# A gated attention and feed-forward block: the multiplication Z of slot 1 ahead of the ratios, the last low part between output halves, and a rearranged head

**Profile.** The page is one execution under the profiler, slowest core; times in us unless marked ns, Lnnn a source line. Parts: engine busy times, 40 slices in busy tenths (PEclk is TensorE's granted clock), DMA queues, the critical chain, the costliest instruction groups (busy, mean ns, idle before and its releaser), DMA issues.

```text
span 122.9 us, 3025 instructions
## 1 busy us (share of the span) xinstructions
PE 114.9 (94%) x932; PEld 94.0 (77%) x932; DVE 98.3 (80%) x354; ACT 96.5 (79%) x215; POOL 87.0 (71%) x106
## 2 busy tenths in 40 slices
PE   6999899999979999999999999999999999999740
PEld 2377779797858978897789878897889788978730
DVE  0886899789895999399969999699969892997782
ACT  0629999987977799979879797979978896777440
POOL 5586468958786898829992999569982689089080
PEclk9999999999999999999999999999999999999999
DMA  3953530007012501232012500220022103000202
GB/s 102 298 131 117 160 112 24 0 1 174 27 34 85 162 21 27 86 115 80 0 40 87 179 3 21 86 99 16 21 86 78 35 4 103 5 21 3 88 0 88
DMA packets 12546, 8.65 MB, mean 70 GB/s; under 512 B 2193, under 2 KB 10898, under 8 KB 12530
## 3 DMA queue, kind: packets, MB, share of 16 engines
q1 hardware_dynamic: 11008, 7.26, 19.9%
q10 hardware_dynamic: 1522, 1.20, 3.7%
HBM read 5.36 MB, written 2.11 MB: 61 GB/s over the span
## 4 chain that ended last, share of the span: by engine, by line
PE 73%; ACT 12%; issue 5%; DVE 4%; POOL 2%; ACTq 1%; DVEq 0%; POOLq 0%
PE ps L1220 9%; PE ps L1183 9%; PE ps L1152 6%; PE ps L1162 5%; PE ps L1119 5%; PE ps L1044 5%; PE ps L1206 4%; PE ps L1089 4%; PE ps L1144 4%; PE ps L1174 3%; PE ps L1092 3%; PE ps L1090 3%; PE ps L1196 3%; PE ps L1085 3%; PE ps L1130 2%
## 5 line engine op out<-in xcount | busy, mean ns | idle before, releaser
L314 POOL TENSOR_TENSOR rstd<-var,mhalf 128x8 f32<-128x8 f32 x7 | 13.6, 1939 | 11.2 <-DVE var L511 11.2
L598 DVE TENSOR_TENSOR gated<-ps,g 128x256 f32<-128x256 f32 x32 | 11.3, 416 | 11.2 <-PE ps L1196 11.2
L1183 PEld LDWEIGHTS ps<-a,v 128*128 128x128 f32 x128 | 15.4, 192 | 0.9 <-issue 0.4
L1220 PE MATMUL ps<-wo,gated 128*128 128x128 f32 x128 | 15.8, 277 | 0.0
L1183 PE MATMUL ps<-a,v 128*128 128x128 f32 x128 | 15.8, 276 | 0.0
L1220 PEld LDWEIGHTS ps<-wo,gated 128*128 128x128 f32 x128 | 15.0, 192 | 0.7 <-issue 0.5
L385 POOL TENSOR_TENSOR rest<-ffn,xb 128x512 f32<-128x512 f32 x7 | 8.9, 1275 | 7.6 <-DVE ffn L606 6.0
L846 ACT ACTIVATE v<-ps 128x512 f32<-128x512 f32 x16 | 8.8, 590 | 4.7 <-PE ps L1131 4.4
L362 POOL TENSOR_TENSOR lqs<-qb,lqs 32x512 fp32r<-32x512 f32 x8 | 10.1, 1263 | 2.6 <-DVE xa L526 2.0
L576 DVE STREAM_TRANSPOSE lk<-ps 32x128 f32<-32x128 f32 x32 | 10.3, 321 | 1.0
L1162 PEld LDWEIGHTS ps<-w,xr 128*128 128x128 f32 x64 | 8.3, 191 | 3.4 <-issue 3.2
(11 more groups left out here) (116 smaller groups left out, 318.3 us busy)
## 6 DMA issues: line engine op xcount, KB each, us to landing
X<-in_x SPq DMA_DIRECT2D x7, 256.0 KB, 4.4
Q<-ratio_rows SPq DMA_DIRECT2D x7, 256.0 KB, 3.4
out_y<-Y SPq DMA_DIRECT2D x7, 256.0 KB, 2.3
lqs<-lqs ACTq DMA_DIRECT2D x8, 64.0 KB, 2.4
ratio_rows<-qT SPq DMA_DIRECT2D x28, 0.5 KB
kvs<-kvs SPq DMA_DIRECT2D x7, 64.0 KB, 2.0
w<-in_weights SPq DMA_DIRECT2D x1, 320.0 KB, 9.4
w<-in_weights SPq DMA_DIRECT2D x1, 288.0 KB, 3.4
```

The costliest lines, as they stand in the source:

```text
L314: pool.tensor_tensor(rstd[n % 2][:], var[n % 2][:], mhalf[:], ALU.pow).then_inc(rstd_ready, 1)
L598: dve.tensor_tensor(gated[:, c, at], p_att[:, c, at], g[u % 2][:, c, at], ALU.mult).then_inc(gated_ready, 1)
L1183: pe.matmul(p_att[:, c, tile(t)], v[:, t, c * P:(c + 1) * P], a2[:, t, :], start=(t == 0), stop=False, skip_group_check=True)
L1220: last = pe.matmul(dst, gated[:, c, tile(t)], wo[:, c, :], start=False, stop=(c == EC - 1), skip_group_check=True)
```

**Timings so far.**

| what | value |
|---|---|
| median of three runs | 125.19 us |
| the profiled execution's own time | 124.77 us |
| its span in the profile | 122.9 us |
| busy: TensorE, VectorE, ScalarE, GpSimd | 94%, 80%, 79%, 71% of the span |
| chain of work that ended last: TensorE, ScalarE, issue, VectorE, GpSimd | 73%, 12%, 5%, 4%, 2% |
| TensorE idle before the heads product (L1119) of slot 1, until Z of L351 | 0.76 us |
| granted TensorE clock, whole span | 0.998 |

**Computes.**

```python
xn = layernorm(x)                                   # no weights
y = ln(xn, ln1_w, ln1_b)                            # attention branch
qk = silu(y @ Wqk.T + bqk); v = silu(y @ Wv.T + bv); gate = silu(y @ Wg.T + bg)
heads = qk[..., None, :] * gamma + beta             # 4 heads of 32, each rotated (rope)
qq, lq, qk_, lk = map(rope, heads)
quad_out = relu(qq @ qk_.T / 64 + pos_bias) ** 2 @ v  # in groups of 64 tokens
lin_out  = lq @ (lk.T @ v / 256)                    # over the sequence of 256
attn = ln(gate * (quad_out + lin_out) @ Wo.T + bo, ln2_w, ln2_b)
x_prev = shift xn by one token                      # feed-forward branch
xr, xk = mu_r * xn + (1 - mu_r) * x_prev, mu_k * xn + (1 - mu_k) * x_prev
ffn = sigmoid(xr @ W_r.T) * (relu(xk @ W_k.T) ** 2 @ W_v.T)
out = x + attn + ffn
```

**Change tried.** It has five edits. The constant products at the start are 10 instead of 13, and one more is put behind the column products. The tiles of unit 0 are normalised ahead of `wide_columns`, which makes the wide copy of the bias column for `row_product`. In slot 1 the multiplication that makes Z (`rotary_inputs(2)`) goes ahead of `half_ratios(3)` and `ratios(3)`. In the last slot `low_kv` stands between the two halves of `output`, which till now all came before it.

```diff
-WARM = 13
+WARM = 10
...
                     shifts(3)
+                    rotary_inputs(2)
                     half_ratios(3)
                     ratios(3)
-                    rotary_inputs(2)
                     steps(2)
...
-            def output(u):
+            def output(u, tiles=range(NT)):
...
-                for t in range(NT):
+                for t in tiles:
                     normalized(u, t)
...
             first_variances()
+            normalize(0)
             wide_columns()
-            normalize(0)
             split_weights()
...
                     out_scale(u - 1)
-                    output(u - 1)
+                    output(u - 1, range(0, HT))
                     low_kv(u)
+                    output(u - 1, range(HT, NT))
...
             warm_up()
             column_products()
+            keep_warm(1, (0,))
             pe.wait_ge(ident_loaded, 16)
             transposes(0)
```

**Predicted.** From slot 2 on TensorE's nearly gapless stream bounds the kernel, so only its waits in head, slot 1 and last slot count: 0.35 + 0.6 + 0.6 = 1.55 us off 125.19 gives 123.6 us, range 122.8 to 124.8.

**After the run.** The kernel now needs 1.1% less time.

The changed kernel took 123.59 us, the median of four runs, against 124.92 us for four runs of the kernel before. The ratio to the kernel before was 0.9888, with a 95% interval of 0.984 to 0.9936, so it was 1.1% faster. A second session timed the same two kernels again, with 12 and 17 runs, and gave 0.9927 (0.9896 to 0.9958), so 0.7%. The two intervals overlap, and the second is the better measurement, since it has more runs. Seven of 22 executions of the changed kernel and of its variant with VectorE's old order took 126.3 to 126.9 us (one in the first session, five in the second, whose median of 124.22 counts them), while none of 56 of the kernel before did; the ratios leave them out, and why they come is open.

A forecast was written before the change was run, and what follows sets the result against it.

The forecast's parts named there:

- 0.35 in the head: Head: fewer constant products let transposes end up to 0.7 us earlier; VectorE's work in order leaves 0.35 us.
- 0.6 in slot 1: Slot 1: Z moves ahead of two small ratio operations, closing its 0.63 us gap behind the shift; 0.6 us off.
- 0.6 in the last slot: Last slot: with half the output behind it, the low part ends about 0.6 us earlier; 0.6 us off.
- The later ratio: Slot 1: ratio some 1.3 us later delays VectorE's flip and statistics to about 37.6, when gating is due; nothing taken off.
- The clock: Head: thinner start delays TensorE's upper pace, doubling about 2.3 us of work; some 126.3 us; slower by over 1%: 0.05.
- within 1%: Whole kernel: outcome of a time within 1% of before, chance 0.30, against 0.65 for faster by over 1%.

**Why the prediction was right.**

The prediction was 123.6 us (122.8 to 124.8), from a sum of 1.55 us: 0.35 in the head, 0.6 in slot 1, 0.6 in the last slot, taken off a time before of 125.19 us. The kernel took 123.59 us. The three places and what TensorE waits for in each were right. The close hit is partly luck, as two errors cancel. The 125.19 us was the median of three runs and high: later sessions of 35 and 17 runs of the kernel before had medians of 124.32 and 124.50. And the sum was too large: with more runs the change was worth 0.73% (0.4 to 1.0), some 0.9 us and not 1.55.

- **Main cause.** TensorE's stream waited in three separate places, and the change shortened all three. In the first pair of traces it gave 0.57 us in the head (less where TensorE's pace rises early), 0.42 for Z in slot 1 (the wait fell from 0.76 to 0.33 us) and 0.52 for the low part in the last slot (0.75 to 0.23 us). In between, TensorE has almost no gap, so the gains reached the last slot: 0.99 us ahead at slot 1, still 0.94 ahead at the last scores. Timed one at a time, the head edits gave 0.13%, Z first 0.23% and the split output 0.35%; all together gave 0.73%. Of the three alone only the split output is clear of noise in the time (0.09 to 0.62%); for Z first the trace with this edit alone shows the 0.42 us and that it reached the last slot.
- **Slot 1: the mis-sized term.** The prediction took the 0.63 us between the end of the shift and the start of Z as removed. It said "0.6 us comes off the chain"; measured was 0.42. GpSimd started whatever stood behind the shift 0.41 us after the shift's own start: before it was the first small ratio operation, after it is Z (33.92 and 34.33). Only the rest, from that operation's start to Z's, could go, and the profile before had it, 34.90 to 35.32, 0.42 us:

```profile
34.49 0.20 POOL L321 TENSOR_TENSOR shift<-minus,rstd 128x4 f32<-128x4 f32 x1
...
34.90 0.20 POOL L330 TENSOR_TENSOR q_half<-rstd,var 128x4 f32<-128x4 f32 x1 [0.21 <-issue]
...
35.17 0.20 POOL L337 TENSOR_TENSOR q<-q_half,rstd 128x4 f32<-128x4 f32 x1
35.32 1.27 POOL L351 TENSOR_TENSOR Z<-s,cst 64x512 f32<-64x512 f32 x1
```

The Trainium skill, "Perfetto Trace Analysis", section "GPSIMD Engine Instruction", says to time instructions of this engine by the spacing of their starts and not by the reported span. This case agrees: 0.83 us from start to start before and 0.41 after give the 0.42.

- **The later ratio.** That the delayed flip of the ratio and the statistics behind it would cost nothing was right: VectorE waited 0.85 us for the ratio and was still ready 0.18 us before the gating.
- **Last slot.** The prediction said 0.6 us, half of the 1.13 us that four output tiles take VectorE; measured was 0.52. The low part started 1.15 us after the first tile before and 0.65 after, so two tiles still stand ahead of it and 0.50 us went. With only this edit it was 0.64, and TensorE's wait fell to the same 0.23 us. The 0.23 us that is left lies between VectorE's last write of the low part and TensorE's start, 0.25 us after the change and 0.26 before.
- **Head.** The prediction said that the tiles would bind in place of the constant products, that the transposes would end up to 0.7 us earlier, and that VectorE's low part behind them would leave 0.35 us. In the first pair of traces ScalarE's high part started 0.71 us earlier and the first scores 0.57. But this gain is not a fixed number. With the head edits alone the kernel was 0.13% faster (the interval reaches 0), its fastest run was as fast as the fastest before, and only the slow end (124.5 to 125.2 us) went away. The 13 constant products took 4.42, 4.86, 5.30 and 5.59 us in four executions, since TensorE's pace rises (from 0.43 to 0.22 us for a product) at another moment in each. Early, the old head loses nothing (2.53 us from the last tile to the first activation); late, it loses 0.6 to 0.7 (3.25). With 10 constant products it takes 2.66 to 2.68 in every trace. As predicted, VectorE's order is what limits it then: in the four traces with the tiles ahead of the wide copy the low part starts 1.3 us after the last tile, and TensorE waits about 0.23 us for it.
- **What the prediction left out.** The load of the position bias, which the first scores need, landed 9.0 to 10.8 us after its issue in the eight traces. In one of them, with the last slot alone changed, it held the first scores back until 14.54 us, later than the 14.37 of the kernel before, though the work ahead of them had run 0.30 us earlier. It bounds what a shorter head can give, and may be part of why the head alone gave so little; no run separates it.
- **The clock.** The strongest way to the other side, that a thinner start would delay TensorE's upper pace at a cost of 2.3 us, did not happen: the projections ran at 0.23 us for 512 columns in every trace, with 10 products as with 13. It was right to see that the constant products run at the lower pace; the prediction missed that the end of it moves by more than a microsecond from one execution to the next. The Trainium skill, "TensorE: Matmul & The Clock Gate", Part 1, says that the number of slow matmuls at the start varies between runs of one kernel. The traces agree, with the four durations above.
- **How likely a gain over 1% was.** 0.65 was too bold. Two of the first four runs of the kernel before fell at its slow end (125.19 and 125.26), where 35 later runs had a median of 124.32. With more runs the gain is 0.7%, nearer to "within 1%".

What stays open: what each head edit gives by itself. With the wide copy ahead of the tiles again the kernel stood at 0.9901, with 13 constant products again at 0.9939, against 0.9927 with neither, and all three intervals overlap. The traces show that normalising the tiles first has them ready 0.10 us earlier after the input's arrival and starts the low part 0.1 to 0.2 us later behind them, so that it gives next to nothing. The one constant product behind the column products was never taken out alone.

**What to carry to other kernels.**

Look for the places where the densest engine still waits and price each by that engine's own idle time before the operation, counted to what will bind next, a load that lands late among them; gains in separate places then about add. Between neighbours on GpSimd take the spacing of starts, since the gap behind an operation (0.2 us here) can stay when another one moves up behind it. Keep filler work ahead of the first real product shorter than the wait that it fills, even at the lower clock, and judge such a change by the spread of many runs, since a median of three or four can fall on either side.

**What the runs showed of the hardware.**

- The granted clock in the profile's rows was 1.00 from the start of the span, also where constant products of 512 columns came every 0.43 us. With slot 1 alone changed they started at 3.68, 4.11 and 4.33 us, so the same product then came after 0.22, and the projections of 512 columns follow each other after 0.23 us. The first is the pace of 1.2 GHz and the second that of 2.4 GHz, so in the first 4 to 6 us the column did not show which level the engine had; the spacing of equal products did.
- The moment when the pace rises moved between executions of the same head, after continuous products from 1.15 us on in each: 13 products took from 4.42 to 5.59 us.
- With the head shortened, the load of the identity matrix, issued at 1.77 us, is another thing close to the limit: in one trace the transposes waited for it until 6.27 us, although the first tile was ready before. It cost nothing there, as the last tile came at 6.71.
- GpSimd's first two inverse square roots together took 1.59 us in the four traces in which VectorE made its wide copy beside them, and 1.48 to 1.49 in the four in which the copy came later.
- A load of 128 KB issued at 3.6 us, behind the other loads of the start, landed 9.0 to 10.8 us later, and so differed by 1.8 us between executions.
